# Expert weights in 12 pieces during the last two head pairs, and shared products split three ahead and five behind the expert tiles

## The edit

- The one weight buffer becomes two, `w1` and `w2`. Twelve of sixteen weight loads are issued by ScalarE between steps of the last element (`T_WEIGHTS`), the other four after the last denominators have landed. The shared weights and the first two `sT` go ahead of the last two pairs' transfers.
- The products of the last element stand between single products of shared elements 0 and 1. EARLY is 3.
- The residual rows of elements 5 to 7 stay in `xb` and are neither stored nor loaded again.
- In w = 0 the sums of the last pair are inverted at step 6 and multiplied in at step 10; before, these were 7 and 11. Their transfers go ahead of the copies of K.
- Tokens lie on partitions so that one partition holds four neighbouring rows.
- The first element is normalized by VectorE.
- The last result is stored in two halves, and the order of combines and shared sums at the end is another one.

```diff
-EARLY = 4
+EARLY = 3
+LOADED = BATCH - 3
+FIRST_W2 = 4
...
-        w12 = sb("w12", [P, E, DCH * FF + FC * D])
+        w1 = sb("w1", [P, E, DCH * FF])
+        w2 = sb("w2", [P, E, FC * D])
         b1r = sb("b1r", [P, E, FF])
-        acc = sb("acc", [P, TOK_TILES, D])
+        b2r = sb("b2r", [P, E, D])
         hT = sb("hT", [P, FC, NQ])
-        b2r = sb("b2r", [P, E, D])
+        rows = [sb(f"rows{n}", [P, TT, D]) for n in range(LOADED)]
...
+        both = "p (c t d) -> p c t d"
+        yg = [w_[:, 2 * b:2 * b + 2, :].rearrange("p e n -> p (e n)").rearrange(both, t=TT, c=2)
+              for w_ in (w1, w2) for b in range(TT)]
+        acc = [rows[n] if n < LOADED else xb[n % 3] for n in range(BATCH)]
...
-        x_v = x.rearrange("b (t p) d -> b p t d", p=P)
-        out_v = out.rearrange("b (t p) d -> b p t d", p=P)
+        x_v = x.rearrange("b (p t) d -> b p t d", t=TT)
+        out_v = out.rearrange("b (p t) d -> b p t d", t=TT)
+
+        def rows_of(dram, b, base=0):
+            return dram[base + b * NQ:base + b * NQ + NQ, :].rearrange("(p t) d -> p t d", t=TT)
...
-            def load_experts(e0, e1, i):
-                for e in range(e0, e1):
-                    sp.dma_start(w12[:, e, 0:DCH * FF].rearrange("p (c f) -> p c f", f=FF),
-                                 w1T[e].rearrange("(c p) f -> p c f", p=P)).then_inc(w_in2[i], 16)
-                    sp.dma_start(w12[:, e, DCH * FF:].rearrange("p (c n) -> p c n", n=D),
-                                 w2T[e].rearrange("(c p) n -> p c n", p=P)).then_inc(w_in2[i], 16)
 
             def load_shared(n):
                 need(sp, f1_full, FC * (n - 1))
                 sp.wait_ge(xn2T_out, 16 * n + 16)
                 sp.dma_start(sT[n % 2][:], xn2T_dram[n]).then_inc(sT_in[n % 2], 16)
 
-            def load_acc(n0, n1, i):
-                sp.wait_ge(x1_out, 16 * n1)
-                sp.dma_start(acc[:, n0 * TT:n1 * TT, :], x1_dram[n0 * NQ:n1 * NQ, :].rearrange("(t p) d -> p t d", p=P)
-                             ).then_inc(acc_in[i], 16)
+            def load_acc(n):
+                sp.wait_ge(x1_out, 16 * LOADED)
+                sp.dma_start(acc[n][:], rows_of(x1_dram, n)).then_inc(acc_in[n], 16)
...
                 q_again(b, 1)
-                k_again(b, 1)
                 if b:
                     spread_sums(b - 1, PAIRS - 1)
+                k_again(b, 1)
                 q_again(b, 2)
                 k_again(b, 2)
                 spread_sums(b, 0)
-                if b:
+                if 0 < b <= LOADED:
...
+                else:
+                    sp.wait_ge(v_full, BATCH * CC)
+                    sp.wait_ge(q_full, BATCH * PAIRS)
+                    sp.wait_ge(k_full, BATCH * PAIRS * KH)
+                    sp.dma_start(ws1[:], ws1T.rearrange("(c p) f -> p c f", p=P)).then_inc(ws_in, 16)
+                    sp.dma_start(ws2[:], ws2T.rearrange("(c p) n -> p c n", p=P)).then_inc(ws_in, 16)
+                    load_shared(0)
+                    load_shared(1)
...
-            sp.wait_ge(k_full, BATCH * PAIRS * KH)
-            sp.wait_ge(v_full, BATCH * CC)
-            sp.wait_ge(q_full, BATCH * PAIRS)
-            sp.dma_start(ws1[:], ws1T.rearrange("(c p) f -> p c f", p=P)).then_inc(ws_in, 16)
-            sp.dma_start(ws2[:], ws2T.rearrange("(c p) n -> p c n", p=P)).then_inc(ws_in, 16)
-            load_shared(0)
-            load_shared(1)
-            load_experts(0, 3, 0)
             spread_sums(BATCH - 1, PAIRS - 1)
-
-            sp.wait_ge(pv_done, BATCH * STEPS)
-            load_acc(0, 1, 0)
-            load_acc(1, EARLY, 1)
-            load_experts(3, E, 1)
+            load_acc(0)
             load_shared(2)
-            x1_store(BATCH - 1)
+            load_acc(1)
             xn2_store(BATCH - 1)
+            load_acc(2)
             xn2T_store(BATCH - 1)
+            for n in range(3, LOADED):
+                load_acc(n)
             load_shared(3)
-            load_acc(EARLY, BATCH, 2)
             load_shared(4)
-            load_shared(5)
 
             for i in range(XS):
...
+            def load_results(b):
                 for c in range(2):
-                    sp.dma_start(yg[b][:, :, c, :], y_dram[c * YROWS + b * NQ:c * YROWS + b * NQ + NQ, :].rearrange("(t p) d -> p t d", p=P)
-                                 ).then_inc(yg_in[b], 16)
+                    sp.dma_start(yg[b][:, c, :, :], rows_of(y_dram, b, c * YROWS)).then_inc(yg_in[b], 16)
+
+            def result(b):
+                halves = 2 if b == BATCH - 1 else 1
+                for i in range(halves):
+                    t0, t1 = TT // halves * i, TT // halves * (i + 1)
+                    sp.wait_ge(d_ok, TT * b + t1)
+                    sp.wait_ge(acc_ok, TT * b + t1)
+                    sp.dma_start(out_v[b][:, t0:t1, :], acc[b][:, t0:t1, :]).then_inc(y_dma, 16)
+
+            for b in range(4):
+                load_results(b)
+            load_shared(5)
+            for b in range(4, BATCH):
+                load_results(b)
+            for b in range(EARLY):
+                result(b)
             load_shared(6)
+            result(3)
             load_shared(7)
-
-            def result(b):
-                sp.wait_ge(d_ok, TT * b + TT)
-                sp.wait_ge(acc_ok, TT * b + TT)
-                sp.dma_start(out_v[b], acc[:, b * TT:b * TT + TT, :]).then_inc(y_dma, 16)
-
-            for b in range(BATCH):
+            for b in range(4, BATCH):
                 result(b)
-            sp.wait_ge(y_dma, 16 * BATCH)
+            sp.wait_ge(y_dma, 16 * (BATCH + 1))
...
+                        if last and (w, t) in T_WEIGHTS:
+                            load_weights(T_WEIGHTS.index((w, t)))
...
+            def load_weights(i):
+
+                if i == 0:
+                    act.wait_ge(k_full, BATCH * PAIRS * KH)
+                    act.wait_ge(v_full, BATCH * CC)
+                    act.wait_ge(q_full, BATCH * PAIRS)
+                if i == 6:
+                    act.wait_ge(s_full, BATCH * STEPS - WIN)
+                if i < E:
+                    act.dma_start(w1[:, i, :].rearrange("p (c f) -> p c f", f=FF), w1T[i].rearrange("(c p) f -> p c f", p=P)
+                                  ).then_inc(w_in2[0], 16)
+                else:
+                    act.dma_start(w2[:, i - E, :].rearrange("p (c n) -> p c n", n=D),
+                                  w2T[i - E].rearrange("(c p) n -> p c n", p=P)).then_inc(w_in2[1], 16)
...
-            for t in range(TT):
-                tile_normal(0, t)
...
             act.wait_ge(pv_done, BATCH * STEPS)
+            for f in range(FC):
+                hidden(0, f)
+            act.wait_ge(rden_in, 32 * BATCH * PAIRS)
+            for i in range(E + FIRST_W2, 2 * E):
+                load_weights(i)
             act.dma_start(b1r[:], b1.rearrange("e f -> (e f)").partition_broadcast(P)
                           .rearrange("p (e f) -> p e f", f=FF)).then_inc(bias_in, 16)
             act.dma_start(b2r[:], b2.rearrange("e d -> (e d)").partition_broadcast(P)
                           .rearrange("p (e d) -> p e d", d=D)).then_inc(bias_in, 16)
-            hidden(0)
             for t in range(TT):
                 x1_normal(BATCH - 1, t)
-            hidden(1)
+            hidden(1, 0)
             for c in range(DCH):
                 turned_out(BATCH - 1, c)
+            hidden(1, 1)
             gate_exp(BATCH - 1)
+            for f in range(2, FC):
+                hidden(1, f)
             for n in range(2, EARLY):
-                hidden(n)
+                for f in range(FC):
+                    hidden(n, f)
...
-            tile_shift(0)
+            dve.wait_ge(ln_var, 1)
+            dve.wait_ge(ln_rstd, 2)
+            for t in range(TT):
+                nc.vector.tensor_scalar(xn[:, t, :], xb[0][:, t, :], mean[:, t, 0:1], rstd[:, t:t + 1],
+                                        ALU.subtract, ALU.mult).then_inc(xn_ok, 1)
...
-            add_shared(0)
-            for j in range(TT):
-                x1_out_tiles(BATCH - 1, j)
+            add_shared(0, 0)
+            add_shared(0, 1)
             for t in range(TT):
+                x1_out_tiles(BATCH - 1, t)
                 x1_stats(BATCH - 1, t)
             x1_sums(BATCH - 1)
+            add_shared(0, 2)
+            add_shared(0, 3)
             x1_shift(BATCH - 1)
-            add_shared(1)
             for part in range(5):
                 route(BATCH - 1, part)
             slots_read(BATCH - 1)
             route(BATCH - 1, 5)
             slots(BATCH - 1)
-            tables()
+            add_shared(1, 0)
+            add_shared(1, 1)
+            row_table()
+            add_shared(1, 2)
+            add_shared(1, 3)
+            expert_table()
             for n in range(2, EARLY):
-                add_shared(n)
+                for t in range(TT):
+                    add_shared(n, t)
...
-            for n in range(2):
-                combine(n)
-            add_shared(4)
```

(145 more changed lines are left out.)

12 lines of the change are left out of this document (6 added, 6 removed).

## The computation

```python
def layer(x, context):            # x (8, 512, 256), context (8, 1024, 192), float32
    x = x + tanh(g_xattn[0]) * attention(layernorm(x), context)   # 8 heads of 64, output product Wo, + bo
    return x + tanh(g_ffn[0]) * ffn(layernorm(x))

def ffn(xf):                      # 4096 tokens of 256 values
    scores = softmax(xf @ gate_w.T)                 # 8 experts
    topk_w, topk_idx = top_k(scores, 2)
    topk_w = topk_w / (topk_w.sum(-1) + 1e-20)
    h = relu(einsum('td,efd->tef', xf, w1) + b1)    # 512 hidden values
    eo = einsum('tef,egf->teg', h, w2) + b2
    y = einsum('te,teg->tg', comb(topk_w, topk_idx), eo)
    return y + relu(xf @ ws1.T + bs1) @ ws2.T + bs2 # the shared network, every token
```

## The kernel as it stood

| what | value |
|---|---|
| time, median of 3 runs | 1582.14 us (1581.3 to 1582.62) |
| the profiled execution's own time | 1578.85 us |
| its span in the profile | 1577.1 us |
| granted TensorE clock, mean | 0.977 |
| PE busy | 1468.6 us (93%) |
| POOL / ACT / DVE busy | 984.7 / 875.8 / 871.2 us |
| PE busy, 1104 to 1115 us and 1115 to 1130 us | 2.31 of 11 us and 5.12 of 15 us |
| granted clock in those two stretches | 0.79 and 0.50 |
| PE busy, 1190 to 1460 us | 261.60 of 270 us |
| PE busy, 1500 to 1577 us | 63.09 of 77 us |

### Profiler output for the unedited kernel

The page is one execution under the profiler, slowest core; times in us unless marked ns, Lnnn a source line. Parts: engine busy times, 40 slices in busy tenths (PEclk is TensorE's granted clock), DMA queues, the critical chain, the costliest instruction groups (busy, mean ns, idle before and its releaser), DMA issues. The chain is left out here.

```text
span 1577.1 us, 21081 instructions
## 1 busy us (share of the span) xinstructions
PE 1468.6 (93%) x6137; PEld 1093.0 (69%) x6137; DVE 871.2 (55%) x1412; ACT 875.8 (56%) x1630; POOL 984.7 (62%) x861
## 2 busy tenths in 40 slices
PE   3999999999999999999999999999487999999978
PEld 1677777777777777777777777776354676776745
DVE  5667657756766776676677577655131222222244
ACT  2588768658757876866886686686021222222211
POOL 3478658668858858876886885788123666544300
PEclk8899999999999999999999999999799999999999
DMA  4112113113211311311231131125841222222173
GB/s 133 28 35 68 48 36 86 47 28 81 75 27 41 101 41 28 95 47 28 57 86 47 41 88 28 41 62 181 234 144 51 64 64 64 68 64 64 51 244 112
DMA packets 78588, 115.50 MB, mean 73 GB/s; under 512 B 19844, under 2 KB 54148, under 8 KB 78224
## 3 DMA queue, kind: packets, MB, share of 16 engines
q1 hardware_dynamic: 67632, 90.74, 20.2%
q0 software_dynamic: 8992, 18.96, 3.9%
q10 hardware_dynamic: 1856, 4.47, 1.2%
HBM read 62.18 MB, written 26.65 MB: 56 GB/s over the span
## 5 line engine op out<-in xcount | busy, mean ns | idle before, releaser
L485 POOL TENSOR_TENSOR p_lo<-probs,p_hi 128x512 fp32r<-128x512 f32 x512 | 664.5, 1315 | 278.8 <-ACT p_hi L643 277.4
L935 DVE TENSOR_REDUCE mcol<-psMS 128x1 fp32r<-128x1024 f32 x256 | 313.3, 1224 | 163.7 <-PE psMS L1270 160.6
L641 ACT ACTIVATE probs<-bank 128x512 f32<-128x512 f32 x512 | 307.4, 600 | 165.7 <-PE bank L1298 154.8
L643 ACT ACTIVATE p_hi<-bank 128x512 fp32r<-128x512 f32 x512 | 305.1, 596 | 0.0
L1297 PE MATMUL bank<-q,k 128*128 128x512 f32 x512 | 224.8, 439 | 0.6
L1311 PE MATMUL bank<-p_hi,v_hi 128*128 128x512 f32 x512 | 205.3, 401 | 5.0 <-POOL p_lo L485 5.0
L1298 PE MATMUL bank<-q,k 128*128 128x512 f32 x512 | 202.4, 395 | 0.0
L1313 PE MATMUL bank<-p_lo,v_hi 128*128 128x512 f32 x512 | 201.7, 394 | 0.0
L1312 PE MATMUL bank<-p_hi,v_lo 128*128 128x512 f32 x512 | 200.7, 392 | 0.0
L1270 PE MATMUL psMS<-k,q 128*128 128x512 f32 x512 | 163.2, 400 | 7.9 <-DVE mcol L935 5.6
L560 POOL DMA_INDIRECT y_dram<-ys,id_i x72 | 70.5, 979 | 115.6 <-DVE ys L1169 113.1
(11 more groups left out here) (182 smaller groups left out, 2152.8 us busy)
## 6 DMA issues: line engine op xcount, KB each, us to landing
k<-k SPq DMA_DIRECT2D x64, 256.0 KB, 3.5
q<-q SPq DMA_DIRECT2D x64, 128.0 KB, 2.3
denp<-rden_dram SPq DMA_DIRECT2D x64, 128.0 KB, 2.9
w<-y_dram SPq DMA_DIRECT2D x16, 512.0 KB, 8.8
xb<-in_x SPq DMA_DIRECT2D x8, 512.0 KB, 4.6
x_dram<-xb SPq DMA_DIRECT2D x8, 512.0 KB, 3.8
xn_dram<-xn SPq DMA_DIRECT2D x8, 512.0 KB, 5.1
xn2T_dram<-xn2T SPq DMA_DIRECT2D x8, 512.0 KB, 3.2
```

The costliest lines, as they stand in the source:

```text
L485: nc.gpsimd.tensor_tensor(p_lo[:, n % NP, :], probs[:, n % NB, :], p_hi[:, n % NP, :].bitcast(F32), ALU.subtract).then_inc(p_lo_ok, 1)
L641: nc.scalar.activation(probs[:, n % NB, :], psS[n % 2], ACT.Exp, scale=SCALE).then_inc(exp_done, 1)
L643: nc.scalar.activation(p_hi[:, n % NP, :], psS[n % 2], ACT.Exp, scale=SCALE).then_inc(p_hi_ok, 1)
L935: nc.vector.reduce_max(mcol[:, h % 2, t:t + 1], psMS[:], AX.X).then_inc(mx_done, 1)
```

## Timing with the edit

Run time went down by 3.3%.

The changed kernel takes 1529.2 us, the median of 4 runs (1526.52 to 1531.84), against 1581.72 us (1576.8 to 1582.62) for the kernel before on the same chips. The ratio is 0.9674, with a 95% interval of 0.9646 to 0.9702: 52.5 us less. The profiled execution took 1531.84 us, its span is 1529.8 us. The two profiled executions therefore differ by 47.3 us in their spans and not by 52.5: the one of the kernel before lies 2.9 us under its median, this one 2.6 us over.

What follows compares the result with a forecast made beforehand. TensorE was taken to set the time, busy 1468.6 of 1577.1 us, so its idle time counts: 24 + 14 + 8 + 1 - 3 = 44 us, 1582 - 44 = 1538, leaned to 1540 us, between 1529 and 1556.

Steps and rivals of the forecast that it cites:

- the loop: Seven elements where the output product waited 2.7 us for normalization; earlier inverse and normalization save about 2 us each, 14 us.
- the stretch behind attention: From the end of attention to the tiles: tiles start 39 us earlier, 15 of it moved work, so 24 us gain.
- The late sums: After attention, the last pair's sums waited behind three megabytes of expert weights; sending these earlier on another queue gives 21 us.
- The landing of the denominators: After attention: sums land in about 3 us and are normalized near 1105, when two shared products end; no separate term.
- The order behind attention: Finer interleaving of shared products after attention takes 8 us out of waits of 0.7, 3.2 and 4.0 us.
- a new wait ahead of the token lists: Lists come some 26 us after the ranks, with 22 us of products between; TensorE waits 4 us more before their transposition.
- Behind the tiles: One shared element moved there costs 15 us; a shared sum without combine covers a 5.51 us wait and slow products, 8 us.
- The issue of loads by ScalarE: In the last element, ScalarE issues twelve weight loads between exponentials, priced at 3 us in all.
- The way to a slower kernel: Each of twelve issues holds ScalarE 3.85 us, 46 us inside the loop, giving 1584 us; chance of slower 0.02.
- The start: At the start of the kernel, a gain of 1 us.

## Review

### Why the prediction held, and where its sum did not

The prediction was 1540 us (1529 to 1556) and the measured time, 1529.2 us, is at the very edge of the range. The gain was 52.5 us, where the sum gave 44 and the text leaned to 42. That it stayed inside owes something to luck: the loop gave clearly more than its term, the stretch behind attention less.

**The main cause.** TensorE sets the time and lost less of it in idle time and at a low clock. The two largest parts are the earlier normalization of the last head pair in each element and the order of the products behind attention. Putting back only the timing of the normalization, with its transfers behind the copies of K, cost 26.2 us (1555.43 us); putting back only the whole blocks of products cost 21.5 us (1550.71 us). The place of the loads together (shared weights, expert weights and biases) cost 17.5 us (1546.68 us), and four shared elements ahead of the tiles instead of three, with two combines first behind them, 9.0 us (1538.18 us). These sum to 74 us against 52.5 us measured and are not to be added. The overlap lies behind attention: in the traces the blocks lengthen that stretch by 22.6 us and the loads by 16.3, while the kernel before needed there only 21.6 us more than the changed one (36.4 less the 14.8 of the element that moved).

**The loop: right mechanism, the size of the term was off.** The prediction took 14 us, about 2 us in each of seven elements in which the output product waited for the normalization. The waits fell by 16.0 us, from 18.7 to 2.7. What it left out is the clock: a stall of 2.9 us in front of the output product was, in eight of twelve cases, followed by matmuls at the lower of the two clock levels (eight in 3.57 us rather than 1.99; 0.83 of full clock over that stretch of 10 us). What was missing to full clock in the loop is 10.2 us with the old timing put back, 6.8 us in the kernel before, and nothing after the change or in five more kernels with the new timing. So the term is 16.0 + 6.8 = 22.8 us between the two kernels, where 14 were forecast. For the timing put back alone, 16.1 + 10.2 = 26.3 us against 26.2 us measured is closer than the parts deserve: another 3.2 us were lost behind attention, and what the start loses at a low clock differs by 7 us between the two traces. The two profiles show only 16.5 us from the start to the end of attention, in part because the start of the changed kernel's profiled execution lost 3.5 us more at a low clock (0.50 and 0.66 of full clock between 40 and 60 us) and ScalarE's loads cost 1.0 us.

**The late sums: right effect, wrong cause.** The prediction said that the last pair's sums stood behind three megabytes of expert weights and that sending these earlier frees them. The queue in fact held 5 MB ahead of them, the shared weights and two loads of shared elements included, and 3 MB of biases had been issued on ScalarE's queue 0.7 us before the sums, which the prediction did not count. With the weights alone put back, the kernel took 1530.78 us, 1.6 us more, and the sums were seen in 2.7 us. With the shared weights back too, 5 MB in the same queue, the inverse waited 8.5 us for them (1534.24 us). Only with the 3 MB of biases under way as well, on the queue of ScalarE, were the sums seen after 22.4 us, and TensorE waited 18.1 us (1546.68 us). So the pieces spread over the last two head pairs, which name the change, are worth little by themselves: 1.6 us, within the spread of the runs, though in the trace the stretch behind attention was 4.8 us longer with ten of the pieces in it. What freed the sums is mostly that the biases go later (12.4 of the 17.5 us; 7.5 us between the two profiled executions), then that the shared weights go earlier (3.5 us, hardly more than the spread). Whether the earlier shared weights would do without the later biases was not tried. The Trainium skill, "DMA: Bandwidth & Descriptors", section "Issuing engines are not separate DMA queues", says that transfers started by ScalarE, SyncE or GpSimd run on the same 16 engines and interleave. The runs agree: when only the bias loads in ScalarE's queue were put back ahead, the sums in SyncE's queue came 14 us later (22.4 instead of 8.5 us after their issue).

**The landing of the denominators: a term left out.** The prediction had the last normalization done some 10 us after attention. It ended 14.8 us after it (1093.07 against 1078.25). The sums came back in 2.7 us, where 3 were forecast, but the denominators took 6.6 us to land where they take 2.9 elsewhere, with the residual rows issued right behind them (that these are the reason was not tried). TensorE waited 3.28 us and then ran sixteen matmuls in 5.41 us instead of 3.7.

**The order behind attention: near the total, under-priced by itself.** The prediction gave 21 us for the late sums and 8 us for short waits that vanish, and took off 4 us for a new wait ahead of the token lists; that makes 25, where its sum has 24. Measured are 36.4 - 14.8 = 21.6 us, with a new wait of 2.2 us. So 23.8 of the 29 us came, and the missing 5 are the 3.3 us wait and the slow matmuls of the paragraph above. But with only the order of the products put back to whole blocks the kernel took 21.5 us more, not 8. The ranks (the products by which each token gets its place in its expert's list), eight scatters, the gather of the lists and their transposition are a chain of 25 us that begins at the ranks. Products put ahead of the ranks delay it, products behind them fill it. In the kernel before the ranks came 71.0 us after attention, in the changed kernel 38.7 us, with whole blocks 59.4 us. The total came out close because the sum counted the chain, with 26 us from the ranks to the lists and 22 us of products in them; what it did not price is that, with three elements ahead of the tiles, 14 of these 22 us are behind the ranks only by the new order. With whole blocks TensorE stood 11.84 us ahead of the lists. Whole blocks with four elements ahead of the tiles instead of three, which would leave more products for that wait, were not tried beside the new loads.

**Behind the tiles: right.** The prediction took 15 us for one more element there, less 8 us for a stall that is now covered by a shared sum, so 7 us longer; 6.0 us were measured. Four elements ahead instead of three, and two combines first behind the tiles, brought back a stall of 5.05 us and cost 9.0 us; which of the two brings the stall was not separated.

**The issue of loads by ScalarE: priced too high.** The prediction took 3 us for the twelve loads that ScalarE issues between exponentials. Each of the twelve issues took 0.37 to 0.39 us, and only the last four leave a mark in the trace, a wait of TensorE of 1.57 us where 0.58 us stand with the loads in the other queue. From the last output product in the loop to the end of attention it is 95.1 us in the changed kernel (983.11 to 1078.25) and 94.1 both in the kernel before (1000.62 to 1094.72) and with the loads in SyncE's queue: 1.0 us. The way to a slower kernel, 3.85 us for each issue, did not come about: that row was one of ten issues in a row into a queue that was still full of weights, and eight such issues took 23.80 us with the late weights put back. (Twelve times 3.85 us in place of the 3 us would have given 1581 us; the 1584 of the text count the issues twice.)

**The start: no gain.** 1 us was forecast. The first element was normalized 0.5 us earlier, but the first product of Q then waited 1.6 us for a weight load, and the first K product began at 21.56 us, where it had begun at 21.48.

### What to carry to other kernels

Before a late transfer is blamed on the bytes ahead of it in its queue, add up all queues that run at that time, and test each move alone: here the load that the change is named after was not the one that mattered most. Where TensorE is the bottleneck, a stall of some 3 us that comes back in each round can cost more than its length, since matmuls after it may run at the lower clock (8.5 us beside 13.5 us of waits over six rounds here); read the granted clock of the stretch beside the wait. Behind a serial chain such as ranks to lists to gathers, sort the products by what starts the chain, and put the work that nothing waits for after it.

### What the runs showed of the hardware

- Stalls of 2.85 to 2.88 us did not all have the same sequel: eight of twelve were followed by slower matmuls. After the one at 333 us eight matmuls took 3.57 us, after the one at 869 us of the kernel before 1.99 us. The granted clock was 1.00 around the stalls in all seven elements of the changed kernel, six of 0.33 us and one of 0.75.
- Two transfers of 2 KB, issued behind 5 MB in their queue (the first of it 11 us ahead), were seen after 8.5 us; with 3 MB more on another queue, issued 0.7 us before them, after 22.4 us. Behind 3 MB, the first of it 11 us ahead, they were seen after 2.7 us.
- Twelve loads of 512 KB, issued by ScalarE at least 0.5 us apart between its exponentials, took 0.37 to 0.39 us each to issue. Eight issued by SyncE one right after another behind other transfers took 23.80 us in all.
